# The query, key and value stage written out without a loop, with its work spread anew over ScalarE and GpSimd

## What was changed

The stage is written out for all 32 tiles, with Python loops in place of the loops on the engines, and in a new order of steps. The three loads of weights are asked for on ScalarE's queue, in the stage rstd5. ScalarE normalises the tiles and splits off the high part of the weights. The copy of queries and keys to SBUF is gone: they stay in one of five PSUM buffers (two before) until VectorE scales them from there, and the values have one PSUM buffer (two before). The mean squares and the Newton steps are made by GpSimd, for two tiles in one instruction; VectorE's reciprocal and ScalarE's root also take two tiles.

```diff
--- before.py
+++ after.py
@@ -1717,189 +1717,228 @@
...
+def qkv_tensors(nc, mem):
...
+def request_qkv(act, D, Q):
+    act.dma_start(Q["raw"][:], D["r_wqkv"]).then_inc(Q["w_in"], 16)
+    act.dma_start(Q["n1"][:], D["r_n1"]).then_inc(Q["small_in"], 16)
+    act.dma_start(Q["qkw"][:], D["r_qkw"]).then_inc(Q["small_in"], 16)
+def qkv_stage(nc, G, D, Q):
+    TWO, QK, HN = 2, 5, 4
+    LAST = TILES + 6
     with stage(nc, "qkv") as (sb, ps, sem):
...
+        raw, n1, qkw, w_in, small_in = (Q[w] for w in ("raw", "n1", "qkw", "w_in", "small_in"))
...
-        hn = sb("hn", [P, 2, DIM])
+        nb = sb("norm_bias", [P, TILES])
+        hn = sb("hn", [P, HN, DIM])
...
+        sq, qn = sb("sq", [P, 2, 2 * DIM]), sb("qn", [P, 2, 2 * DIM])
+        total, ms, root, rr, tmp = (sb(w, [P, 2, TWO, 2 * HEADS]) for w in ("total", "ms", "root", "rr", "tmp"))
...
-        pqk = [ps(f"qk{k}", [P, 2 * DIM]) for k in range(2)]
-        pv = [ps(f"v{k}", [P, DIM]) for k in range(2)]
...
+        pqk = [ps(f"qk{k}", [P, 2 * DIM]) for k in range(QK)]
+        pv = ps("v", [P, DIM])
...
         with nc.Block() as block:
...
             def _(sp):
-                sp.dma_start(raw[:], D["r_wqkv"]).then_inc(w_in, 16)
...
+                for n in range(TILES):
+                    sp.wait_ge(out_ready, n + 1)
+                    sp.wait_ge(v_ready, n + 1)
+                    sp.dma_start(D["QKV"][:, n].rearrange("q p e -> p q e"), out[:, n % 4]).then_inc(stored[n % 4], 16)
...
-                slots(sp, [(0, store)], TILES, 4)
...
+                    sp.wait_ge(s, 4 * TILES)
...
             def _(pe):
...
+                def turn(n):
+                    pe.wait_ge(normed, n + 1)
+                    if n >= 2:
+                        pe.wait_ge(xl_ready, KC * (n - 1))
...
+                        m = pe.transpose(turned[n % 2][:, c * P:(c + 1) * P], hn[:, n % HN, c * P:(c + 1) * P], G["EYE"][:])
+                    m.then_inc(h_turned, 1)
+                def product(n):
+                    pe.wait_ge(xl_ready, KC * n + KC)
+                    if n >= QK:
+                        pe.wait_ge(qn_ready, n - QK + 1)
+                    for to, cols in ((pqk[n % QK][:], slice(0, 2 * DIM)), (pv[:], slice(2 * DIM, 3 * DIM))):
+                        if n and cols.start:
+                            pe.wait_ge(v_ready, n)
...
-                slots(pe, [(1, turn), (2, product)], TILES, 4)
+                            m = mm3(pe, to, xh[:, n % 2, c], xl[:, n % 2, c], wh[:, c, cols], wl[:, c, cols], c == 0, c == KC - 1)
+                    m.then_inc(made, 1)
+                turn(0)
+                turn(1)
+                pe.wait_ge(wl_ready, 1)
+                for s in range(TILES):
+                    product(s)
+                    if s + 2 < TILES:
+                        turn(s + 2)
...
             def _(act):
...
+                def normalise(n):
+                    if n >= HN:
+                        act.wait_ge(h_turned, n - HN + 1)
+                    act.activation(hn[:, n % HN], G["X"][:, n, :], ACT.Identity, scale=G["RH"][:, n:n + 1],
+                                   bias=nb[:, n:n + 1]).then_inc(normed, 1)
+                def high(n):
+                    act.wait_ge(h_turned, n + 1)
+                    if n >= 2:
+                        act.wait_ge(made, n - 1)
+                    for c in range(KC):
+                        act.activation(xh[:, n % 2, c], turned[n % 2][:, c * P:(c + 1) * P], ACT.Identity, scale=n1[:, c:c + 1])\
+                           .then_inc(xh_ready, 1)
+                def square(n):
+                    if n >= 2:
+                        act.wait_ge(summed, n - 1)
+                    act.activation(sq[:, n % 2], pqk[n % QK][:], ACT.Square).then_inc(squared, 1)
+                def values(n):
+                    act.wait_ge(made, n + 1)
+                    if n >= 4:
+                        act.wait_ge(stored[n % 4], 16 * (n // 4))
+                    act.copy(out[:, n % 4, :, P:].rearrange("p q (h e) -> p q h e", h=4)[:, :, :, 0:HD],
+                             pv[:].rearrange("p (q h e) -> p q h e", q=QUADS, h=4)).then_inc(v_ready, 1)
+                def square_root(j):
+                    act.wait_ge(ms_ready, j + 1)
+                    act.activation(root[:, j % 2], ms[:, j % 2], ACT.Sqrt).then_inc(root_ready, 1)
+                act.wait_ge(nb_ready, 1)
+                for n in range(2):
+                    normalise(n)
+                act.wait_ge(w_in, 16)
+                act.copy(wh[:], raw[:]).then_inc(wh_ready, 1)
...
-                    act.copy(qk[:, k], pqk[k][:]).then_inc(copied.sem, 1)
...
-                slots(act, [(1, high), (3, root_), (2, square)], TILES, 4)
+                high(0)
+                for n in range(2, 4):
+                    normalise(n)
+                for s in range(LAST):
+                    if 0 <= s - 1 < TILES:
+                        if s == 1:
+                            act.wait_ge(ones_ready, 4)
+                        values(s - 1)
+                    if s + 1 < TILES:
+                        high(s + 1)
+                    if s % 2 == 1 and 0 <= s - 3 < TILES:
+                        square_root((s - 3) // 2)
+                    if 0 <= s - 1 < TILES:
+                        square(s - 1)
+                    if s + 4 < TILES:
+                        normalise(s + 4)
...
             def _(pool):
...
+                def weigh(n):
+                    pool.wait_ge(qn_ready, n + 1)
+                    if n >= 4:
+                        pool.wait_ge(stored[n % 4], 16 * (n // 4))
+                    pool.tensor_tensor(out[:, n % 4, :, 0:P], qn[:, n % 2].rearrange("p (q e) -> p q e", q=QUADS),
+                                       qkw[:].rearrange("p (q e) -> p q e", q=QUADS), ALU.mult).then_inc(out_ready, 1)
+                def mean_square(j):
+                    pool.wait_ge(summed, TWO * j + TWO)
+                    pool.tensor_scalar(ms[:, j % 2], total[:, j % 2], 1.0 / HD, RMS_EPS, ALU.mult, ALU.add).then_inc(ms_ready, 1)
+                def root_step(j):
+                    k = j % 2
+                    pool.wait_ge(guess_ready, j + 1)
+                    pool.wait_ge(ms_ready, j + 1)
+                    pool.tensor_tensor(tmp[:, k], rr[:, k], rr[:, k], ALU.mult).then_inc(root_steps, 1)
+                    pool.wait_ge(root_steps, 3 * j + 1)
+                    pool.tensor_tensor(tmp[:, k], tmp[:, k], ms[:, k], ALU.mult).then_inc(root_steps, 1)
+                    pool.wait_ge(root_steps, 3 * j + 2)
+                    pool.tensor_scalar(tmp[:, k], tmp[:, k], -0.5, 1.5, ALU.mult, ALU.add).then_inc(root_steps, 1)
+                    pool.wait_ge(root_steps, 3 * j + 3)
+                    pool.tensor_tensor(rr[:, k], rr[:, k], tmp[:, k], ALU.mult).then_inc(rr_ready, 1)
+                pool.memset(out[:], 0.0).then_inc(cleared, 1)
+                pool.wait_ge(cleared, 1)
...
-                slots(pool, [(0, weigh)], TILES, 4)
...
+                pool.wait_ge(q_scaled, 1)
+                for s in range(LAST):
+                    if 0 <= s - 5 < TILES:
+                        weigh(s - 5)
+                    if s % 2 == 0 and 0 <= s - 2 < TILES:
+                        mean_square((s - 2) // 2)
+                    if s % 2 == 1 and 0 <= s - 3 < TILES:
+                        root_step((s - 3) // 2)
...
             def _(v):
...
+                def low(n):
+                    v.wait_ge(xh_ready, KC * n + KC)
+                    for c in range(KC):
+                        v.scalar_tensor_tensor(xl[:, n % 2, c], turned[n % 2][:, c * P:(c + 1) * P], n1[:, c:c + 1],
+                                               xh[:, n % 2, c].bitcast(F32), ALU.mult, ALU.subtract).then_inc(xl_ready, 1)
+                def sums(n):
+                    j, i = divmod(n, TWO)
+                    v.wait_ge(squared, n + 1)
+                    if j >= 2:
+                        v.wait_ge(ms_ready, j - 1)
+                    v.tensor_reduce(total[:, j % 2, i], by_head(sq[:, n % 2]), AX.X, ALU.add).then_inc(summed, 1)
+                def guess(j):
+                    v.wait_ge(root_ready, j + 1)
+                    if j >= 2:
+                        v.wait_ge(qn_ready, TWO * (j - 1))
+                    v.reciprocal(rr[:, j % 2], root[:, j % 2]).then_inc(guess_ready, 1)
+                def scale(n):
+                    j, i = divmod(n, TWO)
+                    v.wait_ge(rr_ready, j + 1)
+                    if n >= 2:
+                        v.wait_ge(out_ready, n - 1)
+                    v.tensor_tensor(by_head(qn[:, n % 2]), by_head(pqk[n % QK][:]),
+                                    bc(rr[:, j % 2, i].rearrange("p (h o) -> p h o", o=1), [P, 2 * HEADS, HD]), ALU.mult).then_inc(qn_ready, 1)
+                v.scalar_tensor_tensor(nb[:], G["MEAN"][:], -1.0, G["RH"][:], ALU.mult, ALU.mult).then_inc(nb_ready, 1)
...
-                v.wait_ge(prepared, 7)
...
```

(134 more changed lines are left out.)

## The computation

```python
def _rms(x, w):
    return x * jax.lax.rsqrt(jnp.mean(x * x, axis=-1, keepdims=True) + EPS) * w

h = _rms(x, n1_w)
heads = lambda w_: (h @ w_.T).reshape(B, T, HEADS, HD).transpose(0, 2, 1, 3)
q = _rms(heads(wq), qn_w)
k = _rms(heads(wk), kn_w)
v = heads(wv)
```

## Baseline

| what | value |
|---|---|
| median of 3 runs, lowest, highest | 2629.16, 2622.38, 2632.42 us |
| time of the profiled execution | 2621.28 us |
| its span on the core | 2619.6 us |
| mean granted TensorE clock | 0.913 |
| TensorE busy (matmul) over the whole span | 2114.1 us, 81% |
| VectorE busy | 1766.3 us, 67% |
| ScalarE busy | 1171.1 us, 45% |
| GpSimd busy | 587.8 us, 22% |

### Profiler output for the unedited kernel

How to read it: one execution, slowest core, us unless ns; L and a number is a source line. 1 busy time by engine, 2 the same in 40 slices (tenths; PEclk the granted TensorE clock), 3 DMA queues, 4 the chain that set the end, 5 groups by cost and what they waited for, 6 DMA issues and landing times. The chain is left out here.

```text
span 2619.6 us, 39018 instructions
## 1 busy us (share of the span) xinstructions
PE 2114.1 (81%) x13674; PEld 1587.1 (61%) x13674; DVE 1766.3 (67%) x3031; ACT 1171.1 (45%) x2326; POOL 587.8 (22%) x674
## 2 busy tenths in 40 slices
PE   4799925554888499946499999999665999999997
PEld 2599814333555279935355555554444888888886
DVE  5577679986677668669778888886365444555443
ACT  2466426441755155325147777777563222222221
POOL 3555400000533124323413333331010000000000
PEclk9899958776999799979779999999877999999999
DMA  3000010000000200013401111110233000000001
GB/s 127 9 1 1 1 51 1 0 1 25 1 21 23 73 25 17 1 65 136 131 11 42 42 42 42 42 34 19 72 137 131 17 6 12 17 18 17 18 1 65
DMA packets 105502, 97.66 MB, mean 37 GB/s; under 512 B 8416, under 2 KB 92128, under 8 KB 104800
## 3 DMA queue, kind: packets, MB, share of 16 engines
q1 hardware_dynamic: 104320, 92.67, 11.4%
q10 hardware_dynamic: 992, 2.49, 0.3%
HBM read 57.00 MB, written 38.01 MB: 36 GB/s over the span
## 5 line engine op out<-in xcount | busy, mean ns | idle before, releaser
L2239 DVE TENSOR_REDUCE attention_negmax<-attention_psum_a 128x2 f32<-128x1024 f32 (+3 forms) x384 | 355.2, 953 | 72.4 <-PE attention_psum_a L2145 41.9
L2275 ACT ACTIVATE attention_weights<-attention_psum_b 128x512 f32<-128x512 f32 (+3 forms) x768 | 322.8, 498 | 125.2 <-PE attention_psum_b L2171 122.3
L2744 ACT ACTIVATE moe_hf<-moe_psum_hidden 128x512 f32<-128x512 f32 x176 | 104.6, 600 | 315.7 <-PE moe_psum_hidden L114 304.8
L2171 PE MATMUL attention_psum_b<-attention_qT,attention_kT 64*128 64x512 f32 (+3 forms) x768 | 209.1, 411 | 6.0 <-ACT attention_weights L2275 3.0
L2139 PE MATMUL attention_psum_a<-attention_kT,attention_qT 64*128 64x512 f32 (+3 forms) x768 | 177.8, 407 | 11.0 <-DVE attention_negmax L2239 6.9
L2171 PEld LDWEIGHTS attention_psum_b<-attention_qT,attention_kT 64*128 64x128 f32 x768 | 103.2, 186 | 117.1 <-ACT attention_weights L2275 91.9
L2084 POOL TENSOR_SCALAR_AFFINE_SELECT attention_weights<-attention_weights 128x512 f32<-128x512 f32 x128 | 81.5, 637 | 382.0 <-ACT attention_weights L2275 382.0
L2185 PE MATMUL attention_psum_pv<-attention_weights,attention_v_in 128*32 128x512 f32 (+3 forms) x1536 | 162.8, 503 | 1.0 <-POOL attention_weights L2084 0.9
L2781 DVE CAST moe_A_high<-moe_hf 128x512 fp32r<-128x512 f32 x128 | 54.6, 426 | 130.6 <-ACT moe_hf L2744 130.4
L2139 PEld LDWEIGHTS attention_psum_a<-attention_kT,attention_qT 64*128 64x128 f32 x768 | 91.1, 191 | 57.9 <-DVE attention_negmax L2239 17.6
L2763 DVE SCALAR_TENSOR_TENSOR X<-moe_psum_out,WT,X 128x192 f32 x128 | 53.4, 417 | 83.5 <-PE moe_psum_out L114 83.5
(11 more groups left out here) (450 smaller groups left out, 6696.5 us busy)
## 6 DMA issues: line engine op xcount, KB each, us to landing
qkv<-qkv_out SPq DMA_DIRECT2D x32, 512.0 KB, 2.9
attention_qk_in<-qkv SPq DMA_DIRECT2D x16, 512.0 KB, 4.0
attention_v_in<-qkv SPq DMA_DIRECT2D x16, 512.0 KB, 4.1
xf_turned<-after_xs SPq DMA_DIRECT2D x32, 256.0 KB, 2.0
moe_xs<-xf_turned SPq DMA_DIRECT2D x8, 1024.0 KB, 6.3
X<-in_x SPq DMA_DIRECT2D x4, 1024.0 KB, 12.2
residual<-cross_l_out SPq DMA_DIRECT2D x32, 128.0 KB, 1.7
mlp_r<-residual SPq DMA_DIRECT2D x32, 128.0 KB, 2.0
```

The source lines that it names most:

```text
L2171: pe.matmul(bank[:, 0:cols.stop - cols.start], kT[q, k, h // 2, j * P:(j + 1) * P], qT[q, k, h // 2, cols], start=True, stop=True).then_in ...
L2239: v.tensor_reduce(nm[:, f, i, 2 * p:2 * p + 2], ring_a[x % 2][:, :, 0:n_cols], AX.X, ALU.max, negate=True)\
L2275: act.activation(pt[:, x % PT, h, lo:HALF], ring_b[(k + y) % 3][:, 0:HALF - lo], ACT.Exp).then_inc(b_read.sem, 1)
L2744: act.activation(hf[:, j % 2], hid[u % RING][:], ACT.Gelu).then_inc(act_read.sem, 1)
```

## A guess before measuring

The prediction took VectorE to bound the stage before and TensorE after, at 2.7 us a tile with waits. Savings of 32 + 6 + 1, about 39 us of the 2629, gave 2590 us, range 2577 to 2607.

## Timing with the edit

Change in run time: +3.8%.

The changed kernel takes 2727.23 us (median of 4 runs, 2720.69 to 2728.51), the kernel before, timed beside it, 2625.77 us (2615.24 to 2632.42). The ratio is 1.0384, with a 95% interval of 1.0363 to 1.0405: slower by 3.8%, about 100 us. The forecast was 2590 us.

What follows compares the result with a forecast made beforehand.

Steps and rivals of the forecast that it cites:

- the stage was bound by VectorE before: Stage's steady part: VectorE busy 36.73 of 40 us, against TensorE's 26.32 and ScalarE's 20.26.
- the change takes over 1.2 us a tile from it: VectorE's work in the stage: from 3.4 us a tile to some 2.0 to 2.2.
- The prices: GpSimd in the stage: 1.28 us for weighing, 0.33 us per small step on 64 columns, about 2.35 us a tile.
- TensorE at 2.4 becomes the limit: Stage after the change: TensorE, at 2.4 us a tile, sets the pace, with GpSimd right behind it.
- so I expect 2.7 us a tile and not 2.4: Stage's steady pace: engines waiting in fixed order with little slack add to TensorE's 2.4; 32 tiles save 32 us.
- The way to a slower kernel: GpSimd's small steps take over 1 us, about 3.9 us a tile, kernel about 2632 us; slower by over 0.5%: chance 0.02.
- The head: Stage start to first product: should take 5 us with weights loaded during the stage before, saving 6 us.
- The end, "1 us saved at most": Last product to 1278.37 us: keeps its chain of sums, root, Newton steps, weighing and store; saves 1 us at most.
- The sum of 39 us: Whole kernel: 32 from the tiles, 6 from the head and 1 from the end, about 39 us of 2629.

## Looking back

### Why the prediction was wrong

The main cause: the changed order keeps each output buffer for over four steps, while there are still only four buffers. A buffer is taken when ScalarE copies the values, one step after the product, and comes free when the store has landed, which is after GpSimd's weighing, five steps after the product. The copy of a tile therefore waits for the store of the tile four before it, which is weighed in the same step, and a step becomes as long as copy, split, VectorE's and GpSimd's small steps, weighing and store together, 7.6 us on the mean. In the kernel before, the copy stood in the step of the product and the scaling two steps later, and no copy waited for a store. With eight buffers and nothing else changed, the changed kernel took 2584.1 us in place of 2727.23; with five, 2620.06 us; and the pace of the steps with four, five and eight buffers, 7.6, 3.8 and 2.50 us, follows the chain of about 7.6 us shared by one step, by two, and by five, where TensorE's work is longer.

Point by point:

- That the stage was bound by VectorE before, and that the change takes over 1.2 us a tile from it: right. Its busy time in the stage fell from 117.29 to 69.50 us, 2.2 us a tile. The pace before was misread: the prediction counted 11 tiles in 40 us, about 3.7 us a tile with 3.4 of VectorE and 2.4 of TensorE, but the stretch holds 10.4 tiles, and the copies of the values were 3.83 us apart, with 3.5 and 2.5. At the forecast pace of 2.7 the steps would thus have saved 36 us (32 times 1.13) and not 32. ScalarE stayed near 2 us a tile, as forecast (63.94 us for 32).
- The prices: right for GpSimd. Its steps on 64 columns took 0.24 to 0.32 us, where 0.33 was estimated, and the weighing 1.28 us.
- "TensorE at 2.4 becomes the limit": right for an output ring that is long enough, and only there. With eight buffers TensorE was busy for 38.58 of 40 us.
- The step that failed is "so I expect 2.7 us a tile and not 2.4". It counted the buffers of xh (the high part of the turned tile) and the values' PSUM buffer, and left out the ring of four output buffers and the time that a store needs until it has landed. The real pace was 7.6 us a tile. The way to a slower kernel was sought in GpSimd's small steps, at over 1 us each and 3.9 us a tile, and it is not there: in mid-stage they start 0.33 to 0.41 us apart. They matter by their place in the chain only: when the weighing was moved ahead of them, with the same work, a step shrank from 7.6 to 6.75 us. The wait that TensorE shows for the copy of the values, 76.5 us in all, is not the cause either, since the kernel with eight output buffers has the same single PSUM buffer for the values and is 143 us faster.
- The head: 6 us forecast, 5.3 measured (first product at 1138.77 instead of 1144.10 us).
- The end, "1 us saved at most": wrong in sign. From the last copy of values to the first load of the next stage it took 10.4 us before (1267.98 to 1278.37) and 13.1 after (1363.00 to 1376.10), and in the changed kernel the Newton steps for the last two tiles and then the last three weighings (3.71 us) stand behind each other on GpSimd.
- The sum of 39 us: near what the kernel with eight buffers gives, 42.8 us below the kernel before in time (2626.93 - 2584.1), with a stage of 104.7 us (1132.95 to 1237.67) against 145.7 before. But the terms differ, and that the sum is near is in part luck. The 31 steps from the first copy of values to the last save 41.2 us, at 2.50 instead of 3.83 us each, where 32 were forecast; the way to the first copy, with the longer fill of eight buffers, saves about 3 (the first product comes at 1142.35 instead of 1144.10 us); and the end costs 3.4 more (from 1223.87, 13.8 us).

The Trainium skill, page "DMA: Bandwidth & Descriptors", section "Anatomy of one DMA — SWDGE (gpsimd) path", gives a DMA that GpSimd issues a fixed cost of about 2 us plus its bytes at 436 GB/s. For the 512 KB of a store that makes an estimate of 3.2 us. The stores here are issued by SyncE, so the fit is for another path, and the trace has a little less than the estimate: a median of 2.9 us from issue to landing, and 3.01 us from the end of the weighing to the next copy. The store was no slower than before, where its median was also 2.9 us; it only came to stand in the chain of every step.

The low clock is not the cause. The granted clock in the stage fell from 0.91 to 0.62, and matmuls of 512 columns took 0.59 to 0.70 us on the mean in mid-stage instead of 0.39 to 0.44, but no matmul is in the chain of 7.76 us, and with eight buffers the clock stood at 1.00 in mid-stage.

### What to carry to other kernels

When steps are moved against each other, recount the lifetime of every buffer in steps, from the first engine that writes to it to the landing of the store that frees it. Where that lifetime reaches the number of buffers, a step becomes as long as the whole chain; here one more buffer halved it, from 7.6 to 3.8 us, and three more on top left TensorE as the limit at 2.50 us. Where an engine waits for an instruction that has itself waited, like TensorE for the copy here, follow the waits to the one that a DMA or a busy engine ends. And when a buffer is added at one place and taken from another, as when the values got a second PSUM buffer and the queries and keys kept four of five, look whether the wait has gone or only moved: there TensorE's 76.5 us of waits for the copy gave way to 92.4 us of waits for VectorE's scaling.

### What the runs showed of the hardware that was not expected

VectorE's small multiplication of the head weights (128x256) takes 0.29 us in the kernel before, where it follows GpSimd's fill of the output buffers. In the changed kernel it starts beside that fill and lasts exactly as long:

```profile
1132.78 3.52 POOL L1883 MEMSET qkv_out<- 128x4096 f32 x1 [13.75 <-POOLq L85]
...
1132.93 3.52 DVE L1929 TENSOR_SCALAR qkv_qkw<-qkv_qkw 128x256 f32<-128x256 f32 x1
```

With eight buffers the fill has twice the columns, and both last nearly twice as long:

```profile
1132.95 6.93 POOL L1883 MEMSET qkv_out<- 128x8192 f32 x1 [14.66 <-POOLq L85]
...
1133.10 6.93 DVE L1929 TENSOR_SCALAR qkv_qkw<-qkv_qkw 128x256 f32<-128x256 f32 x1
```

The profile counts this time as busy: 3.2 of VectorE's 69.50 us in the changed stage are of this kind. It costs on the path too: the low part of the weights starts only after it, and the first product came at 1142.35 us with eight buffers and at 1138.77 with four. The Trainium skill, page "SBUF — State Buffer", section "Who interferes with whom", says that an operation such as tensor_scalar in a mode with two ports shares a pair of ports with GpSimd, and that the second to issue is blocked until the first has ended. The trace agrees, with 3.52 against 3.52 us and 6.93 against 6.93, GpSimd's fill each time the first to start, by 0.15 us.
